# Experts' biases loaded last into other buffers and rounded in the first turn, last tiles chosen in the last turn, order tables rewritten

**Trace summary.** How to read it: one execution, slowest core, us unless ns; L and a number is a source line. 1 busy time by engine, 2 the same in 40 slices (tenths; PEclk the granted TensorE clock), 3 DMA queues, 4 the chain that set the end, 5 groups by cost and what they waited for, 6 DMA issues and landing times. The chain is left out here.

```text
span 2612.8 us, 50884 instructions
## 1 busy us (share of the span) xinstructions
PE 2240.2 (86%) x12896; PEld 1958.1 (75%) x12896; DVE 1580.7 (60%) x4994; ACT 1589.0 (61%) x3899; POOL 1312.1 (50%) x1155
## 2 busy tenths in 40 slices
PE   2789998989999899898999989989999989887554
PEld 1678787878888788787888778878888878776343
DVE  3556676666676666666666666666667667664221
ACT  3446666666666666666666766666666666664232
POOL 0344556655555555655555555655555554663233
PEclk7999999999999999999999999999999999997685
DMA  5301222222212222222212222222222222222222
GB/s 140 110 28 49 55 53 51 58 57 57 49 39 56 53 53 51 55 57 57 57 33 55 56 51 49 55 59 57 56 44 46 54 54 51 49 40 41 59 46 29
DMA packets 162217, 141.64 MB, mean 54 GB/s; under 512 B 20756, under 2 KB 155349, under 8 KB 162166
## 3 DMA queue, kind: packets, MB, share of 16 engines
q1 hardware_dynamic: 114310, 89.95, 12.8%
q0 software_dynamic: 47856, 51.08, 11.4%
HBM read 78.66 MB, written 66.01 MB: 55 GB/s over the span
## 5 line engine op out<-in xcount | busy, mean ns | idle before, releaser
L797 POOL TENSOR_TENSOR swap<-swap,rot_tab 128x458 f32<-128x458 f32 x384 | 452.0, 1219 | 225.0 <-ACT swap L921 218.5
L830 POOL DMA_INDIRECT slots<-x2row,index x254 | 251.9, 992 | 601.6 <-DVE heads L1379 472.5
L841 POOL DMA_INDIRECT out<-hb,tile_id x217 | 358.5, 1652 | 230.4 <-ACT hb L1049 98.5
L1166 DVE TENSOR_TENSOR qk<-psA,rot_tab 128x458 f32<-128x458 f32 x384 | 242.7, 632 | 214.4 <-ACT swap L921 207.6
L1173 DVE TENSOR_TENSOR qk<-qk,swap 128x458 f32<-128x458 f32 x384 | 275.9, 732 | 63.2 <-POOL swap L797 61.8
L920 ACT ACTIVATE swap<-psA 64x458 f32<-64x458 f32 x384 | 211.6, 551 | 127.7 <-DVE qk L1173 102.6
L1517 PE MATMUL psF<-w_tok,patch 128*128 128x192 f32 (+1 forms) x1536 | 257.0, 328 | 2.6 <-DMA patch<-in_patches 2.6
L1712 PE MATMUL psF<-w,gT 97*128 (+1 forms) x746 | 182.5, 366 | 86.4 <-ACT gT L1042 52.7
L1517 PEld LDWEIGHTS psF<-w_tok,patch 128*128 128x128 f32 (+1 forms) x1536 | 252.0, 178 | 3.0 <-DMA patch<-in_patches 2.9
L1481 PE MATMUL psA<-x1A_hi,wA_hi 128*128 128x458 f32 x480 | 198.6, 414 | 42.1 <-DMA w_o<-in_w_o 31.3
L1028 ACT ACTIVATE hb<-psF 128x384 f32<-128x384 f32 x202 | 94.3, 467 | 229.8 <-PE psF L1505 182.3
(11 more groups left out here) (241 smaller groups left out, 5970.6 us busy)
## 6 DMA issues: line engine op xcount, KB each, us to landing
patch<-in_patches SPq DMA_DIRECT2D x32, 1176.0 KB, 6.5
xt<-slots SPq DMA_DIRECT2D x245, 100.5 KB, 2.4
out<-hid SPq DMA_DIRECT2D x64, 96.0 KB
out<-hid SPq DMA_DIRECT2D x64, 75.8 KB
slots<-x2row,index POOLq DMA_INDIRECT x254, 2.6
slots<-in_c_fill SPq DMA_DIRECT2D x36, 100.5 KB, 2.5
out<-hb,tile_id POOLq DMA_INDIRECT x217, 3.6
hid<-in_txt SPq DMA_DIRECT2D x64, 24.0 KB
```

What stands on the lines that cost most here:

```text
L797: nc.gpsimd.tensor_tensor(s, s, rot_tab[:, k:k + 1, :].to_broadcast([P, 2, T]), ALU.mult).then_inc(s_sin, 1)
L830: nc.gpsimd.indirect_dma_start(slots, bass.IndirectOffsetOnAxis(ap=index[:, slot, c:c + 1], axis=0), x2row[:, c, :], None).then_inc(s_scat ...
L841: nc.gpsimd.indirect_dma_start(out_rows, bass.IndirectOffsetOnAxis(ap=tokens_of[:, j:j + 1], axis=0), hb[:, buffer_of(p, g), j % 2, :], No ...
L1166: nc.vector.tensor_tensor(qk[:, n, :].rearrange("p (b t) -> p b t", b=2), psA[:, n % 4, 0:TT].rearrange("p (b t) -> p b t", b=2), rot_tab[ ...
```

**Old kernel.**

- median of 3 runs (lowest to highest): 2616.57 us (2610.71 to 2617.12)
- profiled execution: 2614.95 us, span 2612.8 us
- busy: TensorE, weight loads: 2240.2 us (86%), 1958.1 us (75%)
- busy: VectorE, ScalarE, GpSimd: 1580.7 (60%), 1589.0 (61%), 1312.1 us (50%)
- TensorE busy in 0 to 60 us: 14.49 us
- TensorE busy in 320 to 1000 us: 620.63 us of 680
- TensorE busy in 2400 to 2612.8 us: 114.56 us of 212.8
- mean granted TensorE clock: 0.949 of full speed

**Task.**

```python
h = _L0_tok_ref(x, W, b, class_token, pos_embed)      # (64, 197, 192)
h = concatenate([h, txt], axis=1)                     # 229 tokens an image
h = h + attn(layernorm(h), ...)   # 6 heads, rotary, decay mask, group norm, silu gate
h = h + ffn(layernorm(h), ...)

def ffn(x):                       # I = 96, E = 8, K = 2
    w, idx = gate(xt)             # softmax scores, best 2 of 4 groups, best 2 experts
    combine = einsum('tk,tke->te', w, one_hot(idx, E))
    per_expert = swiglu((x @ W1 + B1) * (x @ W3 + B3)) @ W2 + B2
    return einsum('ted,te->td', per_expert, combine) + shared(x)
```

**Change tried.** The bias loads become six, queued behind all other constants, and write to buffers that are idle until the experts start; one row of `w_2` serves as such a buffer and is loaded afterwards. ScalarE rounds the biases in turn 0 in front of the first gate, in seven pieces; VectorE takes the rest in front of the third gate product. The flush has 27 tiles instead of 28. Its tiles are chosen by steps of the last turn's table instead of after it, and the filler rows no longer wait for the last scatter. All five order tables are rewritten.

```diff
 TILES = 7
-FLUSH_TILES = 28
+FLUSH_TILES = 27
+FLUSH_SLOTS = 28
 XROUND = 4
...
-    if name == "pick" and at[0] >= PICKS_ALL and p == LAST:
-        return False
     if name in EXPERTS or (name in BY_GROUP and at[0] in SHARED_GROUPS):
...
 TENSOR = in_order("""
-    project.0  project.1  turn_2.late  project.2  project.3  low_2.late  project.4  project.5  up.0  project.6
-    project.7  up.1  project.8  project.9  project.10  project.11  project.12  project.13  score.0.0  g_turn.0
-    score.0.1  score.1.0  x_in.0  score.1.1  project.14  x_low.0  score.2.0  project.15  up.2  mix.0.0  g_turn.1
-    score.2.1  mix.0.1  down.0  up.3  score.3.0  score.3.1  mix.1.0  down.1  g_turn.2  score.4.0  mix.1.1  pos
-    score.4.1  score.5.0  down.2  score.5.1  gate_in.0  g_turn.3  mix.2.0  mix.2.1  x_in.1  gate_in.1  head_sums
-    x_low.1  gate_in.2  up.4  embed.0  embed.1  g_turn.4  up.5  attn_out.0  attn_out.1  down.3  turn_1  down.4
-    g_turn.5  low_1  down.5
+    project.0  project.1  project.2  turn_2.late  project.3  project.4  low_2.late  project.5  up.0  project.6
+    project.7  project.8  project.9  project.10  project.11  up.1  project.12  project.13  g_turn.0  score.0.0
+    score.0.1  x_in.0  score.1.0  project.14  project.15  x_low.0  score.1.1  mix.0.0  score.2.0  up.2  down.0
+    mix.0.1  score.2.1  score.3.0  g_turn.1  up.3  score.3.1  score.4.0  mix.1.0  g_turn.2  mix.1.1  score.4.1  pos
+    down.1  score.5.0  score.5.1  down.2  gate_in.0  mix.2.0  g_turn.3  mix.2.1  x_in.1  gate_in.1  head_sums  x_low.1
+    gate_in.2  up.4  embed.0  embed.1  g_turn.4  up.5  attn_out.0  attn_out.1  down.3  turn_1  down.4  g_turn.5  low_1
+    down.5
 """)
 
 
 SCALAR = in_order("""
-    lo_1.late  norm_2.late  change.0  scaled.5.late  change.1  hi_2.late  change.2  change.3  lo_2.late  change.4
-    change.5  half.0  logits.0  change.6  change.7  logits.1  half.1  change.8  change.9  tanh.0  exp  value.0
-    value.1  change.10  g_copy.0  change.11  x_hi.0  x_lo.0  tanh.1  value.2  value.3  half.2  g_copy.1  retained.0
-    half.3  tanh.2  g_copy.2  retained.1  tanh.3  scaled.2  copy  g_copy.3  retained.2  x_hi.1  x_lo.1  half.4
-    scale_a.0  gate_tanh.0  gate_tanh.1  scale_b.0  scale_b.1  scale_a.1  tanh.4  scale_b.2  scale_a.2  gate_tanh.2
+    lo_1.late  norm_2.late  change.0  scaled.5.late  change.1  change.2  hi_2.late  change.3  lo_2.late  change.4
+    change.5  logits.0  half.0  change.6  change.7  change.8  change.9  logits.1  tanh.0  value.0  half.1  value.1
+    g_copy.0  exp  change.10  change.11  x_hi.0  value.2  value.3  x_lo.0  tanh.1  half.2  tanh.2  half.3  g_copy.1
+    g_copy.2  retained.0  retained.1  tanh.3  scaled.2  g_copy.3  retained.2  x_hi.1  x_lo.1  copy  gate_tanh.0
+    half.4  scale_b.0  scale_a.0  scale_a.1  gate_tanh.1  gate_tanh.2  scale_b.1  tanh.4  scale_a.2  scale_b.2
     g_copy.4  half.5  norm_1  tanh.5  scaled.3  hi_1  scaled.4  g_copy.5
 """)
 
...
 VECTOR = in_order("""
-    pick.38.late  pick.39.late  pick.40.late  pick.41.late  pick.42.late  cos.0  sin.0  cos.1  sin.1  pick.43.late
-    cos.2  sin.2  cos.3  sin.3  cos.4  pick.0  cos.5  prod.0  sin.4  clip_e.0  sin.5  clip_o.0  cos.6  pick.1  cos.7
-    sin.6  sin.7  lin.0  pick.2  cos.8  prod.1  cos.9  pick.3  glu.0  sin.8  sin.9  masked.0.0  pick.4  cos.10
-    masked.0.1  pick.5  clip_o.1  cos.11  masked.1.0  pick.6  clip_e.1  pick.7  sin.10  pick.8  lin.1  pick.9
-    masked.1.1  pick.11  fate.0  pick.12  glu.1  pick.13  sin.11  pick.14  pick.15  prod.2  pick.17  clip_o.2
-    clip_e.2  finish.0  masked.2.0  masked.2.1  lin.2  pick.18  masked.3.0  glu.2  pick.19  prod.3  masked.3.1
-    clip_e.3  finish.1  masked.4.0  pick.20  clip_o.3  pick.21  masked.4.1  lin.3  pick.22  pick.23  masked.5.0
-    pick.24  pick.25  glu.3  pick.26  masked.5.1  variance.0  variance.1  pick.27  pick.28  variance.2  factors.0
-    fate.1  factors.1  factors.2  prod.4  pick.29  clip_o.4  gate_mul.0  clip_e.4  lin.4  glu.4  tokens.0  gate_mul.1
-    pick.30  pick.31  gate_mul.2  pick.32  tokens.1  stats_1  prod.5  pick.33  add_attn.0  pick.34  clip_e.5  pick.35
-    add_attn.1  clip_o.5  pick.36  lin.5  stats_2  glu.5  pick.37
+    cos.0  sin.0  cos.1  sin.1  cos.2  pick.41.late  sin.2  cos.3  sin.3  pick.42.late  cos.4  cos.5  sin.4
+    pick.43.late  sin.5  cos.6  prod.0  cos.7  sin.6  clip_e.0  clip_o.0  sin.7  lin.0  cos.8  pick.0  cos.9  pick.1
+    glu.0  sin.8  pick.2  sin.9  pick.3  pick.4  masked.0.0  cos.10  masked.0.1  cos.11  masked.1.0  pick.5  prod.1
+    sin.10  clip_e.1  pick.6  clip_o.1  masked.1.1  pick.7  pick.8  pick.9  pick.11  sin.11  pick.12  lin.1  pick.13
+    masked.2.0  glu.1  prod.2  pick.14  clip_o.2  clip_e.2  pick.15  masked.2.1  lin.2  finish.0  masked.3.0  pick.17
+    glu.2  pick.18  prod.3  masked.3.1  fate.0  pick.19  masked.4.0  clip_e.3  clip_o.3  masked.4.1  lin.3  pick.20
+    finish.1  pick.21  masked.5.0  pick.22  pick.23  glu.3  pick.24  pick.25  pick.26  masked.5.1  pick.27  fate.1
+    variance.0  variance.1  variance.2  pick.28  factors.0  gate_mul.0  pick.29  factors.1  factors.2  pick.30
+    pick.31  prod.4  pick.32  clip_e.4  pick.33  pick.34  pick.35  clip_o.4  gate_mul.1  lin.4  glu.4  gate_mul.2
+    pick.36  pick.37  tokens.0  tokens.1  stats_1  pick.38  add_attn.0  prod.5  clip_e.5  add_attn.1  clip_o.5  lin.5
+    stats_2  pick.39  pick.40  glu.5
 """)
 
 GPSIMD = in_order("""
-    rstd_2.late  add.3.late  by_sin.0  by_sin.1  by_sin.2  by_sin.3  add.4.late  by_sin.4  by_sin.5  add.5.late
-    by_sin.6  by_sin.7  by_sin.8  by_sin.9  add.6.late  by_sin.10  by_sin.11  scatter.0  scatter.1  add.0  scatter.2
-    gn_rstd  add.1  scatter.3  scatter.4  gated.0  gated.1  gated.2  scatter.5  scatter.6  rstd_1  scatter.7  add.2
+    scatter.6.late  scatter.7.late  add.2.late  rstd_2.late  add.3.late  by_sin.0  by_sin.1  by_sin.2  by_sin.3
+    by_sin.4  by_sin.5  add.4.late  by_sin.6  by_sin.7  add.5.late  by_sin.8  by_sin.9  add.6.late  by_sin.10
+    by_sin.11  scatter.0  scatter.1  scatter.2  scatter.3  gn_rstd  add.0  add.1  gated.0  scatter.4  gated.1  gated.2
+    scatter.5  rstd_1
 """)
 SYNC = in_order("""
-    fetch.0  fetch.1  fetch.2  fetch.3  load  store.0  fetch.4  store.1  fetch.5  fetch.6  text
+    fetch.0  fetch.1  fetch.2  fetch.3  store.0  fetch.4  load  fetch.5  fetch.6  store.1  text
 """)
...
-FLUSH_GROUPS = FLUSH_TILES // 2
-FLUSH_ROUNDS = FLUSH_TILES // XROUND
+FLUSH_GROUPS = (FLUSH_TILES + 1) // 2
+FLUSH_ROUNDS = FLUSH_SLOTS // XROUND
...
-        bias_f = qk_flat[:, 0:FFC]
-        BIASES = [k * I + (E if k else 0) for k in range(4 * NE)]
-        strict_f = xt[:, XROUND - 1, 0:P]
-
-        J0 = FLUSH_TILES
+        strict_f = hb_flat[:, PIECE:PIECE + P]
+        bias_at = [(w_2[0:1, :], 0, 2 * NE), (xt[:, :, :].rearrange("p a b -> p (a b)")[0:1, :], 18, 8),
+                   (gT[:, :, :].rearrange("p a b -> p (a b)")[0:1, :], 26, 5),
+                   (trial[:, :, :].rearrange("p a b -> p (a b)")[0:1, :], 31, 2), (cmp[0:1, :], 33, 2),
+                   (hb_flat[0:1, PIECE + P:], 35, 1)]
+        bias_parts = [(bias_at[0][0][:, 0:I], 0), (bias_at[0][0][:, I:2 * NE * I], I + E)]
+        bias_parts += [(row[:, 0:n * I], k * I + E) for row, k, n in bias_at[1:]]
...
-                sp.wait_ge(s_wiped, 1)
-                for k, first in enumerate(BIASES):
-                    sp.dma_start(bias_f[0:1, first:first + I], a["b_13"][0:I, k // 4, k % 4:k % 4 + 1].rearrange("i o -> o i"),
-                                 allow_slow_non_contiguous=True).then_inc(s_bias, 16)
...
-                const(s_ffn_const, w_2[0:I, :].rearrange("i (e d) -> i e d", d=D), a["w_2"].rearrange("(e i) d -> i e d", i=I))
+                const(s_ffn_const, w_2[1:I, :].rearrange("i (e d) -> i e d", d=D), w_2_rows[1:I])
...
+                by_row = a["b_13"].rearrange("i c j -> (c j) i")
+                for row, k, n in bias_at:
+                    sp.dma_start(row[:, 0:n * I].rearrange("o (k i) -> o k i", i=I),
+                                 by_row[k:k + n, 0:I].rearrange("(o k) i -> o k i", o=1),
+                                 allow_slow_non_contiguous=True).then_inc(s_bias, 16)
+                for j in range(FLUSH_SLOTS):
                     sp.dma_start(slots[DUMMY + j * P:DUMMY + (j + 1) * P, :], a["c_fill"]).then_inc(s_fill, 16)
 
             def before_experts():
-                sp.wait_ge(s_fill, 16 * FLUSH_TILES)
+                sp.wait_ge(s_set, SET_BIAS)
+                const(s_ffn_const, w_2[0:1, :].rearrange("i (e d) -> i e d", d=D), w_2_rows[0:1])
+                sp.wait_ge(s_fill, 16 * FLUSH_SLOTS)
 
             def before_flush():
                 pass
...
             def fill(p, e):
 
-                sp.wait_ge(s_scat, scattered(PAIRS - 1))
...
                     if turn_is(p, FLUSH):
+                        sp.wait_ge(s_scat, scattered(PAIRS - 1))
                         sp.wait_ge(s_filler, 16 * E)
                         sp.wait_ge(s_top, top(FLUSH, ROWS_PICK))
```

(76 more changed lines are left out.)

**Outcome.** Run time went up by 2.9%.

| | before | after |
|---|---|---|
| median | 2613.72 us | 2692.03 us (2682.08 to 2695.84) |
| ratio | | 1.0293 (1.0273 to 1.0314) |
| span of the profiled execution | 2612.8 us | 2680.3 us |
| first projection | 70.92 us | 51.99 us |
| from the first to the last group-statistics matmul, 31 turns | 2260.8 us, 72.93 a turn | 2355.7 us, 75.99 a turn |

The change is 2.9% slower (the median of before is that of more runs than ahead of the prediction). Start and flush gained what was forecast, or nearly; the turns lost 3.06 us each, 95 us in all. In the profiled executions the parts add up: 19.6 us gained up to the first group statistics, 94.9 lost in the turns, 7.8 gained from there to the end, together the 67.5 us between the spans.

The account below looks back on a forecast made before the run. The prediction took a start of 70.9 us, turns paced by TensorE and a flush set by serial adds: 2616.6 - 13 (start with rounding) - 8 (flush) - 2 (turns) = 2594 us, range 2576 to 2610.

Parts of the forecast that it names:

- Start: Before the first projection: bias loads and rounding leave the chain, weight pieces still wait for normalising and splitting; about -17 us.
- ScalarE, VectorE and GpSimd do the same work: In the turns: new tables near the old in cyclic order; 0 to -0.3 us a turn, about -2 over 29 turns.
- The rival that I named: add.0 and add.1 back to back before the gating products cost TensorE 1 us a turn: about 2621 us; chance of slower 0.07.
- Turns: The repeated turns, in which TensorE sets the pace: 0 to -0.3 us each, about -2 us in all, the widest term.
- The rounding in turn 0: In the first turn: 3.09 us on ScalarE and an estimated 4 on VectorE, partly filling idle time; 4 us charged.
- Flush: After the turns, a serial chain of adds: one tile fewer gives -4.4 us, earlier fetches -4, together -8.
- One add less: In the flush's chain of adds, 4.36 us a step: the 28th tile goes, -4.4 us.
- The earlier choice and fetches: At the flush's beginning: fetches start some 10 us earlier, no more than about 5 comes through; -4 us taken.

**Why the prediction was wrong.**

**The main cause.** The new tables put a tiny VectorE subtraction with two operands in SBUF (pick.36, 128x8, a step in choosing the next tiles) beside a pair of GpSimd products that also work in SBUF (the gated products). It is held until they are through: its median grew from 0.16 to 2.51 us. Behind it in VectorE's order stands tokens.0, which frees the PSUM bank of TensorE's next step, so between 320 and 2300 us TensorE stood idle for 54.5 us in 26 turns, 2.1 us each. With that pick and the next moved three steps back, and nothing else changed, the kernel took 2609.3 us instead of 2692.03, so 83 of the 95 us that all the tables together cost hang on it. An idle subtraction with two constant operands, put where the pick had stood, brought 2663.4 us; a reduction there that read one operand left it at 2609.4. That the number of operands decides, and not the kind of operation, also rests on an addition with one operand in PSUM that took its usual 0.34 us in the middle of the pair.

**What failed: "ScalarE, VectorE and GpSimd do the same work", and so 0 to -0.3 us a turn.** The prediction took the new tables to be near the old ones and the turns to stay as long. That was the term of the sum that went wrong: it measured +3.06 us a turn, +95 us over 31 turns, against a forecast of about -2 in all. The work was the same, but its duration was not. VectorE was busy for 1580.27 us instead of 1472.77 in the turns with almost the same instructions. I compared the tables in cyclic order for dependences and for the engines' loads, and not for which VectorE instructions would run beside which GpSimd instructions. The trace before already showed such stretching: beside a gated product the glu product took 0.87 us, where 0.36 is its time alone. The Trainium skill, SBUF — State Buffer, section Who interferes with whom, states the rule that I left out: a VectorE instruction with two SBUF inputs contends with a GpSimd instruction that reads SBUF, one with at most one input outside the 2-port modes does not. The runs with two operands (2663.4 us) and with one (2609.4) agree with that rule.

**The rival that I named, add.0 and add.1 (adds of two tiles to the output) back to back ahead of the gated products, for 2621 us.** (Its own terms, 2594 and 29 us, make 2623.) Right in part. The gated products end up to 1.8 us later (59.5 instead of 57.7 us into the turn for the first, medians of turns 8 to 27), and with GpSimd's old table alone the kernel took 2611.6 us in one execution. But this did not reach TensorE: after the change it stood idle for 0.0 us ahead of its output projections between 320 and 2300 us, and with the picks out of the way and GpSimd's table still new the kernel took 2609.3. The new GpSimd order only moved the pair of gated products, without a gap between them, onto the pick. VectorE's new table costs little without GpSimd's. GpSimd's new table beside VectorE's old one was not run; that it costs little as well rests on the run with the picks moved.

**Turns, the rest.** Of the 3.06 us a turn 2.42 came back with the picks moved (75.99 to 73.57). 2.1 of these are the wait itself; the clock may be part of the rest: the granted clock was 1.2 instead of 2.4 GHz for 78 us between 320 and 2300 us, after 41 before and 48 with the picks moved. But it was so for 68 us with GpSimd's old table (2611.6 us) and for 61 with the one-operand instruction (2609.4), so it does not simply follow from the wait; this was not tested. TensorE's own busy time between the first and the last group statistics rose by 46.6 us with the same matmuls, and by 25.8 with the picks moved. The 0.6 us a turn that still separate 73.57 from the 72.93 of before are 20 us over 31 turns; 5.9 of them lie in turn 0 with the moved rounding (from the first projection of turn 0 to that of turn 1), the rest comes from the tables and was not taken apart: at 2609.3 us the new tables without the blocked pick are still 12 us slower than the old ones with the same start and flush (2597.35).

**Start: -17 us forecast, and -18.9 measured** for the first projection (70.92 to 51.99). The mechanism was right: the 36 bias loads and their rounding left the chain ahead of it, and the weight pieces still stand in it.

**The rounding in turn 0: 4 us charged, and 9.6 measured** with the old tables (60.86 to 70.44 us from the first projection of turn 0 to that of turn 1), 5.3 with the new ones. The seven pieces on ScalarE and the seven on VectorE stand one after the other in the chain from the group statistics to the output projection, 3.6 and 5.0 us in that run, and the first two on VectorE took 2.84 us beside a gated product. Of the 7.1 us that I expected for them I took nearly half for hidden; with the old tables none was, with the new ones the charge is nearly right, though there the other changes in turn 0 are in the number too.

**Flush: -8 us forecast, and -7.8 measured** from the last group statistics to the end. One add less gives 4.3, and 26 steps of 4.31 instead of 4.36 us another 1.1; the last 1.0 lies in the last turn. The earlier choice and fetches were to give 4 and gave 1.3 (the first add 19.0 us behind the last turn's last add, before 20.3): the first product does follow the fate at once, as forecast, but the first add comes 15.1 us behind it and no longer 11.5, with a wait of 1.86 us for rows still being fetched in between. The total is near the forecast in part by luck: the shorter steps (1.1) and the last turn (1.0), which I had not counted, stand in for the missing 2.7.

**In all:** with the five old tables the kernel took 2597.35 us, so the forecast of 2594 was near what the moved loads, the rounding and the flush give; with errors that partly cancel: there the rounding cost 5.6 us more than charged and the flush gave 1.4 less, while the start gave 1.5 more. The tables turned that into 2692.

**What to carry to other kernels.**

When an order changes, compare more than dependences and loads: mark the VectorE instructions that read two SBUF operands and stand beside GpSimd instructions on SBUF, and keep what TensorE waits for out from behind them. Look also at when such an instruction starts: in this kernel one that started 0.67 us into a GpSimd product lost 0.18 us, one that started ahead of two in a row lost 2.3. A busy total that rises while the instructions stay the same, and a tiny instruction with a long median, show such a meeting at once. To test it, put an idle instruction of the same operands in the place, and one that reads a single operand.

**What the hardware showed.**

- The held subtraction outlasted two GpSimd products in a row: in the turn shown it started at 1695.74 us, between them no gap opened, and it ended at 1698.25 with the second. 2.5 us is the length of that stretch and not the instruction's own time, which is 0.16; a product of 128x192 that started with such a pair, with GpSimd's old table, was held in the same way, for 2.17 us.
- Two products in a row do not always hold to the end. Before, a two-operand test of 128x56 that started 0.67 us into the first product ended 0.07 us behind it and not behind the second: a median of 0.39 us, its shortest 0.21, in 30 turns. With tokens.0 moved ahead, the pick started with the first product and was held through both (1.98 us). So the place in the pair decides; why was not tested.
- A VectorE instruction with one operand in PSUM ran through beside the same products: with the picks moved, the half of tokens.1 that started 1.1 us into them took 0.34 us, as it did outside them.
- An indirect DMA that GpSimd issues did not hold such an instruction by itself. In the trace after, 440 VectorE instructions with two operands in SBUF ran beside one of them and no other GpSimd instruction, and none took over 0.07 us more than the shortest of its kind. With the scatter ahead of the pair (1695.22 us, 1.02 us) the pick was nevertheless held from 1695.74, 0.53 us before the first product's record begins. GpSimd's spans are rough, so whether the hold of a product begins before its record, or the scatter takes part when a product follows at once, stays open. What the products hold without it is the 1.98 us of the run with tokens.0 moved ahead, where the scatter was through when the pick started.
